# Expert products turned in a routed expert layer: w0 and w1 in the array, token rows streamed

### What does this kernel compute?

```python
gate_logits = jnp.einsum('bsd,de->bse', x, gate_kernel)
top_k_weights, top_k_indices = jax.lax.top_k(gate_logits, TOP_K)
top_k_weights = jax.nn.softmax(top_k_weights.astype(jnp.float32), axis=-1).astype(x.dtype)
one_hot = jax.nn.one_hot(top_k_indices, NUM_EXPERTS, dtype=x.dtype)
combine = jnp.einsum('bsk,bske->bse', top_k_weights, one_hot)
h0 = jnp.einsum('bsd,edm->bsem', x, w0_kernel)
h1 = jnp.einsum('bsd,edm->bsem', x, w1_kernel)
inter = jax.nn.silu(h0) * h1
out = jnp.einsum('bse,bsem,emd->bsd', combine, inter, wo_kernel)
```

### Which lines change?

In `hidden` the operands change places: blocks of 128 columns of w0 and w1 are stationary and the 128 turned token rows stream, 16 matmuls of 128 columns for 4 of 512. The product then stands in PSUM with the hidden width on the partitions, so `turn_inter` on TensorE and `take_inter` on VectorE are gone, and `gate_h` writes `intT` itself. For the 31 slots whose expert is read from the table, ScalarE copies that expert's w0 (128x1024) and VectorE its w1 to one of two fixed buffers, and `hidden` reads these. The ring of result buffers `yo` goes from 2 + 10 of their own to 14 in turn, and VectorE's loop over slots is unrolled.

```diff
--- before.py
+++ after.py
@@ -62,7 +62,7 @@
 RING = S1 + 8
 NX = NS - NE
 SENDS = ((0, 6), (6, 11), (11, 2 * NTB))
-OWN_YO = 10
+RY = 14
 EARLY = 5
 assert NS % 2 and NS - T * 2 // P <= 8
 
@@ -232,10 +232,10 @@
         xg = take(2 * XW).rearrange("p (r n) -> p r n", r=2)
         xgT = take(2 * KD * P).rearrange("p (r k n) -> p r k n", r=2, k=KD)
         sil = take(2 * MLP).rearrange("p (r n) -> p r n", r=2)
-        inter = take(2 * MLP).rearrange("p (r n) -> p r n", r=2)
         intT = take(2 * MLP).rearrange("p (r k n) -> p r k n", r=2, k=KM)
-        yo = take((2 + OWN_YO) * DM).rearrange("p (r n) -> p r n", n=DM)
+        yo = take(RY * DM).rearrange("p (r n) -> p r n", n=DM)
         gsel = take(2 * DM).rearrange("p (r n) -> p r n", r=2)
+        own_w0, own_w1 = (hT[:, k, :].rearrange("p (r k n) -> p r k n", r=2, k=KD) for k in range(KD))
 
         x_in, small_in, w_in, sels_in = [sem(f"x_in{q}") for q in range(4)], sem("small_in"), sem("w_in"), sem("sels_in")
         cT_in, ident_in, wmod_col_in, wmod_row_in, wa_in, wC_in = (sem(n) for n in ("cT_in", "ident_in", "wmod_col_in", "wmod_row_in", "wa_in", "wC_in"))
...
@@ -907,28 +907,25 @@
 
             def hidden(s2, r, e=None):
                 if e is None:
-                    e = expert_of(s2, r)
+                    pe.wait_ge(w0_own, s2 * 2 + (r + 1))
+                    pe.wait_ge(w1_own, s2 * 2 + (r + 1))
+                    of = own_w0[:, r], own_w1[:, r]
                 else:
                     pe.wait_ge(we_in[e // 2], 16 * 3 * 2)
+                    of = w0_sb[:, e], w1_sb[:, e]
                 pe.wait_ge(xT_done, s2 * 2 + (r + 2))
                 pe.wait_ge(inter_done, s2 * 2 + (r + 1))
-                for bank, w, ready in ((2 + 2 * r, w0_sb, h0_mm), (3 + 2 * r, w1_sb, h01_mm)):
-                    for k in range(KD):
-                        m = pe.matmul(PS[:, bank, :], xgT[:, r, k, :],
-                                      w[:, bass.ds(e, 1), k, :].rearrange("p e n -> p (e n)"), start=k == 0, stop=k == KD - 1)
+                for bank, w, ready in ((2 + 2 * r, of[0], h0_mm), (3 + 2 * r, of[1], h01_mm)):
+                    for j in range(KM):
+                        for k in range(KD):
+                            m = pe.matmul(PS[:, bank, P * j:P * j + P], w[:, k, P * j:P * j + P], xgT[:, r, k, :],
+                                          start=k == 0, stop=k == KD - 1)
                     m.then_inc(ready, 1)
-
-            def turn_inter(s2, r):
-                pe.wait_ge(inter_done, s2 * 2 + (r + 3))
-                pe.wait_ge(iT_done, s2 * 2 + (r + 1))
-                for k in range(KM):
-                    m = pe.transpose(PS[:, 1, P * k:P * k + P], inter[:, r, P * k:P * k + P], ident[:, :])
-                m.then_inc(iT_mm, 1)
 
             def outward(s2, r, e=None):
                 if e is None:
                     e = expert_of(s2, r)
-                pe.wait_ge(iT_done, s2 * 2 + (r + 2))
+                pe.wait_ge(inter_done, s2 * 2 + (r + 3))
                 pe.wait_ge(yo_done, s2 * 2 + (r + 1))
                 for k in range(KM):
                     m = pe.matmul(PS[:, 6 + r, 0:DM], intT[:, r, k, :],
@@ -938,7 +935,6 @@
             pe.wait_ge(x2_step, NT)
             pe.sem_inc(xT_done, 1)
             pe.sem_inc(inter_done, 2)
-            pe.sem_inc(iT_done, 1)
             pe.sem_inc(yo_done, 2)
             turn(0, 0)
             turn(0, 1)
@@ -947,7 +943,6 @@
                 for r in range(2):
                     following = 2 * s2 + r + 1
                     turn(s2 + 1, r)
-                    turn_inter(s2, r)
                     if following == NE:
                         pe.wait_ge(c_over, 1)
                     hidden(s2 + r, 1 - r, following if following < NE else None)
...
@@ -1218,6 +1209,12 @@
                 act.wait_ge(inter_done, s2 * 2 + (r + 1))
                 act.activation(sil[:, r, :], PS[:, 2 + 2 * r, :], ACT.Silu).then_inc(sil_done, 1)
 
+            def own_first(s2, r):
+                e = act.value_load(etab[0:1, bass.ds(s2 * 2 + r, 1)], min_val=0, max_val=NE - 1)
+                act.wait_ge(h0_mm, s2 * 2 + (r - 1))
+                act.activation(own_w0[:, r], w0_sb[:, bass.ds(e, 1)].rearrange("p e k n -> p (e k) n"), ACT.Copy).then_inc(w0_own, 1)
+
+            act.sem_inc(w0_own, NE)
             act.sem_inc(h01_mm, 2)
             gap_exp(1)
             take_rows(0, 0)
@@ -1236,11 +1233,17 @@
                             act.wait_ge(known, 2)
                         for i in range(NE // 2):
                             tail(NE // 2 * r + i)
+                    if s2 == NE // 2 - 1:
+                        if r == 0:
+                            act.wait_ge(c_over, 1)
+                        own_first(s2 + 1, r)
             with act.Fori(NE // 2, SPAIRS) as s2:
                 for r in range(2):
                     take_rows(s2 + 1, r)
+                    own_first(s2 + 1, r)
                     silu_h(s2 + r, 1 - r)
             take_rows(SPAIRS + 1, 0)
+            own_first(SPAIRS + 1, 0)
             silu_h(SPAIRS, 1)
             silu_h(SPAIRS + 1, 0)
 
@@ -1616,13 +1619,13 @@
             def gate_h(s2, r):
                 dve.wait_ge(sil_done, s2 * 2 + (r + 1))
                 dve.wait_ge(h01_mm, s2 * 2 + (r + 3))
-                dve.wait_ge(iT_mm, s2 * 2 + (r + 1))
-                dve.tensor_tensor(inter[:, r, :], sil[:, r, :], PS[:, 3 + 2 * r, :], ALU.mult).then_inc(inter_done, 1)
-
-            def take_inter(s2, r):
-                dve.wait_ge(iT_mm, s2 * 2 + (r + 3))
                 dve.wait_ge(oe_mm, s2 * 2 + (r + 1))
-                dve.tensor_copy(intT[:, r].rearrange("p k n -> p (k n)"), PS[:, 1, :]).then_inc(iT_done, 1)
+                dve.tensor_tensor(intT[:, r].rearrange("p k n -> p (k n)"), sil[:, r, :], PS[:, 3 + 2 * r, :], ALU.mult).then_inc(inter_done, 1)
+
+            def own_second(s2, r):
+                e = dve.value_load(etab[0:1, bass.ds(s2 * 2 + r, 1)], min_val=0, max_val=NE - 1)
+                dve.wait_ge(h01_mm, s2 * 2 + (r + 1))
+                dve.tensor_copy(own_w1[:, r], w1_sb[:, bass.ds(e, 1)].rearrange("p e k n -> p (e k) n")).then_inc(w1_own, 1)
 
             def noted_of(s2, r):
                 slot = bass.ds(s2 * 2 + r, 1)
@@ -1634,10 +1637,6 @@
                 dve.wait_ge(meta_done, s2 * 8 + (4 * r + 1))
                 dve.tensor_tensor(wtab[:, slot], wsel[:, slot], xg[:, r, DM + 4:DM + 5], ALU.add).then_inc(meta_done, 1)
 
-            def yo_of(s2, r):
-                own = isinstance(s2, int) and 2 * s2 + r < OWN_YO
-                return 2 + 2 * s2 + r if own else r
-
             def leave(s2, r):
                 slot = bass.ds(s2 * 2 + r, 1)
                 dve.wait_ge(meta_done, s2 * 8 + 4 * (r + 1))
@@ -1647,12 +1646,12 @@
                 dve.wait_ge(gsel_done, s2 * 2 + (r + 1))
                 dve.wait_ge(oe_mm, s2 * 2 + (r + 3))
                 dve.wait_ge(yo_free, s2 * 2 + (r + 1))
-                dve.scalar_tensor_tensor(yo[:, yo_of(s2, r), :], PS[:, 6 + r, 0:DM], wtab[:, slot], gsel[:, r, :],
+                dve.scalar_tensor_tensor(yo[:, (2 * s2 + r) % RY, :], PS[:, 6 + r, 0:DM], wtab[:, slot], gsel[:, r, :],
                                          ALU.mult, ALU.mult).then_inc(yo_done, 1)
 
             dve.tensor_tensor(grow[:, 1, 1, :], grow[:, 1, 1, :], grow[:, 0, 1, :], ALU.subtract).then_inc(regated, 1)
             dve.wait_ge(regated, 1)
-            dve.sem_inc(iT_mm, 2)
+            dve.sem_inc(w1_own, NE)
             dve.sem_inc(oe_mm, 2)
             noted_of(0, 0)
             noted_of(0, 1)
@@ -1660,28 +1659,23 @@
 
             def slots_of(s2, between):
                 for r in range(2):
-                    take_inter(s2, r)
                     noted_of(s2 + 1, r)
+                    if s2 + 1 >= NE // 2:
+                        own_second(s2 + 1, r)
                     gate_h(s2 + r, 1 - r)
                     leave(s2, r)
                     if between:
                         between.pop(0)()
 
             between = [count_slots, expert_of_slots, rows_of_slots]
-            slots_of(0, between)
-            slots_of(1, between)
-            for s2 in range(2, OWN_YO // 2):
-                slots_of(s2, None)
-            with dve.Fori(OWN_YO // 2, SPAIRS) as s2:
-                slots_of(s2, None)
-            take_inter(SPAIRS, 0)
+            for s2 in range(SPAIRS):
+                slots_of(s2, between)
             noted_of(SPAIRS + 1, 0)
+            own_second(SPAIRS + 1, 0)
             gate_h(SPAIRS, 1)
             leave(SPAIRS, 0)
-            take_inter(SPAIRS, 1)
             gate_h(SPAIRS + 1, 0)
             leave(SPAIRS, 1)
-            take_inter(SPAIRS + 1, 0)
             leave(SPAIRS + 1, 0)
 
 
...
@@ -1809,10 +1803,9 @@
                 gp.wait_ge(yo_done, 2 + slot + 1)
                 if slot:
                     gp.wait_ge(added, 16 * slot)
-                if slot > OWN_YO:
```

(9 more changed lines are left out.)

### What did one profiled run look like?

One profiled execution on the slowest core, in us unless ns is written; L12 is line 12 of the kernel. 1 busy time (PEld: TensorE's weight loads), 2 busy tenths in 40 slices (PEclk: granted clock), 3 DMA queues, 4 the chain that ended last, 5 costly groups with the idle time before them and its releaser, 6 DMA issues. The chain is left out here.

```text
span 828.8 us, 9235 instructions
## 1 busy us (share of the span) xinstructions
PE 732.0 (88%) x2238; PEld 363.5 (44%) x2239; DVE 623.9 (75%) x826; ACT 339.3 (41%) x383; POOL 514.0 (62%) x271
## 2 busy tenths in 40 slices
PE   5799998888788887878888997997899999999994
PEld 3344443333333332322534432457466656665662
DVE  4368889999899998999999998986454444444542
ACT  1678776445554353543645637431211111111110
POOL 1002223899899999999999999877443333222222
PEclk9899999999899899999999997998799999999998
DMA  9264733877667666676888968858753323223220
GB/s 288 72 166 149 215 151 104 204 190 184 186 155 184 179 175 178 166 205 172 199 235 216 257 190 239 224 135 268 239 172 53 58 39 49 43 47 46 40 30 0
DMA packets 62297, 126.41 MB, mean 153 GB/s; under 512 B 11898, under 2 KB 33850, under 8 KB 62140
## 3 DMA queue, kind: packets, MB, share of 16 engines
q1 hardware_dynamic: 50468, 116.12, 52.2%
q0 software_dynamic: 7152, 8.48, 6.0%
q10 hardware_dynamic: 4648, 1.48, 0.8%
HBM read 98.08 MB, written 24.69 MB: 148 GB/s over the span
## 5 line engine op out<-in xcount | busy, mean ns | idle before, releaser
L1726 POOL TENSOR_TENSOR pool<-pool,hT 128x1024 f32<-128x1024 f32 x92 | 214.7, 2355 | 15.1 <-PE PS L705 15.0
L705 PE MATMUL PS<-pool,ident 128*128 128x512 f32 x368 | 191.3, 645 | 27.6 <-POOL pool L1726 26.9
L1096 ACT ACTIVATE PS<-pool,negA 128x1024 f32<-128x1024 f32 x128 | 143.1, 1118 | 176.1 <-DVE pool L1407 176.1
L1814 POOL DMA_INDIRECT out<-uT,ptab x39 | 60.9, 1560 | 145.0 <-DVE uT L1650 96.7
L1407 DVE TENSOR_TENSOR_SCAN pool<-PS,pool 128x1024 f32<-128x1024 f32 x64 | 143.0, 2274 | 0.0
L917 PE MATMUL PS<-pool,uT 128*128 (+1 forms) x312 | 142.4, 600 | 0.0
L705 PEld LDWEIGHTS PS<-pool,ident 128*128 128x128 f32 x368 | 69.4, 200 | 107.3 <-issue 53.3
L687 PE MATMUL PS<-pool 96*128 96x512 bf16 x256 | 79.7, 393 | 27.4 <-DVE pool L1395 13.5
L1620 DVE TENSOR_TENSOR uT<-uT,PS 128x512 f32<-128x512 f32 x39 | 26.9, 689 | 84.8 <-PE PS L917 81.3
L1726 POOL TENSOR_TENSOR Y<-pool,hT 128x1024 f32<-128x1024 f32 x36 | 84.0, 2358 | 3.4 <-PE PS L705 3.4
L1750 POOL TENSOR_TENSOR spread<-spread,pool 128x1024 f32<-128x1024 f32 x32 | 75.3, 2354 | 14.3 <-ACT spread L1102 13.9
(11 more groups left out here) (205 smaller groups left out, 873.5 us busy)
## 6 DMA issues: line engine op xcount, KB each, us to landing
hT<-C_scratch SPq DMA_DIRECT2D x128, 512.0 KB, 5.4
pool<-in_w SPq DMA_DIRECT2D x16, 512.0 KB
uT<-expert_in_scratch SPq DMA_DIRECT2D x39, 130.5 KB
Y<-Y SPq DMA_DIRECT2D x32, 128.0 KB, 2.4
C_scratch<-Y SPq DMA_DIRECT2D x8, 512.0 KB, 2.6
pool<-du_scratch SPq DMA_DIRECT2D x8, 512.0 KB, 6.4
Y<-in_wo SPq DMA_DIRECT2D x8, 512.0 KB
expert_in_scratch<-zrow SPq DMA_DIRECT2D x16, 130.5 KB, 6.4
```

What stands on the lines that cost most here:

```text
L705: m = pe.matmul(PS[:, 6 + half, :], ident[:, :], prod_k[:, HF * half:HF * half + HF], start=False, stop=k == DS - 1)
L1096: act.activation(pair(2 * (k % 2)).unsqueeze(1), delta[:, chunk_at(g2, r), :], ACT.Exp, scale=decay[:, bass.ds(g2 * (2 * DS) + n, 1)]).the ...
L1726: gp.tensor_tensor(to, hst[:, k % HR, :], crep[k % RC], ALU.mult).then_inc(prod_done, 1)
L1814: gp.indirect_dma_start(out=out, out_offset=bass.IndirectOffsetOnAxis(ap=ptab[:, slot:slot + 1], axis=0), in_=yo[:, 2 + slot if slot < OWN ...
```

### What were the times without the change?

| what | value |
|---|---|
| median time of 3 runs | 827.43 us (823.42 to 829.99) |
| profiled execution, its own time | 830.71 us |
| span of its profile | 828.8 us |
| granted TensorE clock, mean | 0.957 of full speed |
| TensorE matmul busy (PE) | 732.0 us, 88% |
| VectorE busy (DVE) | 623.9 us, 75% |
| GpSimd busy (POOL) | 514.0 us, 62% |
| ScalarE busy (ACT) | 339.3 us, 41% |
| from 640 us to 680 us: PE / DVE / ACT / POOL busy | 39.60 / 18.11 / 6.89 / 14.21 us |
| granted clock from 640 us to 680 us | 1.00 |

### Faster or slower?

Run time went down by 1.2%.

| | before | after |
|---|---|---|
| median | 827.37 us (4 runs) | 816.65 us (811.09 to 819.17, 4 runs) |
| ratio of times, 95% interval | | 0.9879 (0.9839 to 0.9919) |
| profiled execution, its span | 830.71 / 828.8 us | 814.60 / 812.8 us |
| mean granted TensorE clock | 0.957 | 0.964 |
| first slot's first transpose to the end of the span | 585.04 to 828.8: 243.8 us | 581.68 to 812.8: 231.1 us |

The change takes 10.7 us off the median, 1.2%. The two profiled executions lie 16.0 us apart, but only 12.6 us of that is in the expert slots. The other 3.4 us arose before the first slot, in code that the change does not touch, where the granted clock was 0.95 before and 0.97 after up to 580 us. That part is not the change's.

A forecast was written before the change was run, and what follows sets the result against it. TensorE was taken to bound the expert slots: 39 slots save 13 to 17 us, the last slot's copy about 1 us, GpSimd's backlog may keep 1 us or so; sum -16 us, 811.5 us predicted, range 807 to 820 us.

The forecast's parts named there:

- TensorE bounds the slots, everything else waits for it: Expert slots: one follows another in 5.82 us on TensorE at full granted clock, with no idle time between.
- The four transposes cost 0.43 to 0.44 us: Turning of the gated product in each slot: four transposes, weight loads some 0.11 us apart, so 0.43 to 0.44 us goes.
- `hidden` takes 3.42 to 3.52 us, as loads and streams overlap as in the transposes: In each slot, 32 load records for 8, at 0.107 to 0.110 us each, replace 3.44 us; the slot takes 5.38 to 5.48 us.
- The copies of the chosen expert add nothing: Per slot, ScalarE about 1.1 us and VectorE about 1.2 us; both under half busy with a slot of lead, nothing added.
- GpSimd's backlog lasts nearly to the end and may keep 1 us: Indirect DMAs, 4.65 us apart, stay quicker than a slot; their backlog lasts nearly to the end, perhaps keeping 1 us.
- The last slot loses a copy, about 1 us: End of the expert slots: a copy ahead of the last `outward` goes, saving about 1 us.

### Why was the prediction right, and where its size was off?

What was forecast: 811.5 us, in a range from 807 us to 820 us, faster by over 1% as the likeliest. Measured: 816.65 us, a gain of 10.7 us where 16 us were expected; that is 1.2%, with an interval from 0.8% to 1.6%, so that it is over 1% is likely and not certain. The direction and the mechanism held, one term was mis-sized, and a small one (the last slot) was wrong.

The main cause of the gain: TensorE is the only engine that paces the expert slots, and the swap of operands takes four 128x128 float32 transposes, 0.44 us, out of its 5.82 us a slot. With four transposes of a constant put back into the changed kernel, waited for by nobody, a slot went from 5.52 us to 5.96 us, the time from the first slot to the end from 231.1 us to 247.7 us, and the whole kernel to 830.1 us, 0.55% above the one before. So the 0.44 us of transposes are worth all of the gain and more.

- **"TensorE bounds the slots, everything else waits for it": right.** In the changed kernel PE is busy 40.00 of every 40.00 us from 600 us to 800 us.
- **"The four transposes cost 0.43 to 0.44 us": right.** Their line in the chain was 0.44 us.
- **"`hidden` takes 3.42 to 3.52 us, as loads and streams overlap as in the transposes": this is the term that was off.** They do overlap, but `hidden` takes 3.57 us: a record of 128 columns takes 111.6 ns, and the estimate was 107 to 110 ns. That is 0.13 us a slot above the 3.44 us before, and the estimate had -0.02 to 0.08 us. (From the forecast's own terms a slot comes to 5.36 to 5.47 us, where it gave 5.38 to 5.48 us; it took 5.52 us.) The kernel before with its 512-column matmuls cut into 128-column ones, and nothing else changed, shows the same 3.57 us and was 0.87% slower (0.59% to 1.15%). Over 38 passes the slots give 38 x 0.297 = 11.3 us, where 13 to 17 us stood in the sum. The error was to take a quarter of a 512-column record as the price of a 128-column one: each added record costs something of its own, 2.5 ns when 512 columns were cut to 256 (8 more records, 0.020 us), and 7.5 ns when these were cut to 128 (16 more, 0.120 us). The Trainium skill, in "TensorE: Matmul & The Clock Gate", section "Back-to-back issue gap", gives an isolated matmul at the upper clock its columns divided by 2.4 GHz plus 2.5 ns, and says that this counts too little for few columns. By that rule, 32 records for 8 add 24 x 2.5 = 60 ns to `hidden`, an estimate from that page. The traces differ from its first term, since a float32 record takes about twice that for its columns (430 ns for 512); they agree with the 2.5 ns from 512 to 256 columns, and show that it is too little at 128, where `hidden` grew by 0.13 to 0.14 us in all.
- **"The copies of the chosen expert add nothing": right, and they were cheaper than thought on one side.** ScalarE took 1.06 us (1.1 expected) and VectorE 0.70 us (1.2 expected, read from an operation with two inputs, one in PSUM). The slots that copy take the same 5.52 us as the first eight, which do not. This holds with the longer ring of result buffers; with the old one, `hidden` waited for VectorE's copy once, as told below.
- **"GpSimd's backlog lasts nearly to the end and may keep 1 us": it kept none in the changed kernel.** The indirect DMAs caught up with the slots at 745 us, long before the end at 812.8 us.
- **"The last slot loses a copy, about 1 us": wrong, it was worth nothing.** The kernel before did have 0.88 us of idle time ahead of its last `outward`, and the changed one has none. But the end doesn't wait for that `outward`: it waits for the indirect DMA of the slot before the last to land, and then for the last one. From the `outward` of the slot before the last to the end of the span it is 15.8 us in both kernels.
- **What the sum did not have.** In the kernel before, TensorE also waited in its first pass for the first gated product (0.62 us), and once at 673 us, 0.40 us, behind a result buffer. The profile names nothing for the first of these waits; in the same kernel with 128 columns a matmul it puts 0.63 us there down to VectorE's gating. Both waits are gone. The first two passes won 0.7 us beyond their share of the slots, and the pass at 673 us 0.7 us (it took 6.48 us against 5.82 us). So 11.3 + 0.7 + 0.7 = 12.7 us, against 12.6 us measured from the first slot to the end. That these 1.4 us came near the 1 us put down for the last slot is luck.

Two parts of the change had no price in the forecast, and the traces say that the gain leans on the first and perhaps on the second. The first is the result buffers: with the old arrangement (ten slots with their own, then two in turn) put back into the changed kernel, TensorE stood idle for 2.74 us at one place and the next `hidden` ran at a lower clock, 4.3 us in all in the trace and 3.6 us from the first slot to the end. The medians don't show it (1.2% faster than before with either ring). The second is that TensorE's operands in `hidden` lie at fixed addresses. That this counts was seen in the kernel before with its transposes left out and its wide streams kept: slots that take their expert from a register took 5.63 us and not 5.38 us, since 0.24 us of register work was no longer covered by queued transposes. With a fixed expert the 0.24 us vanished. What the changed kernel would lose with a register in `hidden` wasn't measured, and neither was what the unrolling of VectorE's loop is worth by itself.

### What carries over to other kernels?

- Where TensorE paces a stage, an operand swap that makes the product come out turned is worth the transposes that it saves, less what every added matmul and load costs (5.8 ns each here, from 512 columns to 128); measure the narrow form by itself, since a quarter of a wide matmul is too low a price.
- When queued work on an engine is cut, look at what it covered: the register reads ahead of the next operation, and the buffers that a slower engine hands back. Here the bare cut of the transposes won 0.6%, and the cut with fixed addresses and a longer ring 1.2%, though its streams were the costlier ones.
- Before a saving at the end of a program is put into a sum, follow the chain that ends last: an engine's last wait may be off it.

### What did the runs show of the hardware that was not expected?

- A float32 matmul of 128 columns on a freshly loaded 128x128 operand keeps pace with its loads almost fully: 32 loads and 32 streams in 3.57 us, while PEld was busy 38.2 of 40 us. Still, the records added by going from 256 columns to 128 cost 7.5 ns each, and those added from 512 to 256 only 2.5 ns.
- Register reads and address work of TensorE's queue came to light as 0.24 us of "issue" when only two transposes (0.22 us) stood in the queue behind which they could run, and not at all with six (0.66 us).
- One idle time of 2.74 us cost more than itself: the granted clock fell to a mean of 0.71 in the 4.8 us behind it, and after 5.89 us of idle time it was 0.52, near the lower of its two levels (1.2 of 2.4 GHz), in the 3.3 us behind it; then it was 1.00 again.
